# Projection one ahead of the conv fold, block 0 in two-part products, the state row by TensorE, and variances by VectorE's statistics

## The edit

Warm-up has 15 products instead of 20. The vectors come with projection one's weight in one load, behind the first pair of X; LN1's first pair is normalised ahead of everything else, and projection one of pair 0 stands ahead of the conv fold, its result copied out of PSUM. Weights 0 and 1 are split into parts before block 0, and block 0 takes the same three products as the other blocks. GpSimd writes the states into column 0 of zeroed 32-column tiles; eight TensorE products in four column groups sum them with C, before LN2. LN3 and LN4 take mean and variance from bn_stats and bn_aggr. Lines around the edits are reordered on every engine.

```diff
...
 COPIED = (3, 2, 4, 5)
-CENTRED_LATE = (2, 4)
+CENTRED_LATE = (0, 2, 4)
 CHAIN = (5, 0, 6, 0, 0, 0)
-WARM_UP = 20
+WARM_UP = 15
...
             pair(0)
-            sy.dma_start(vec[:], vec_d).then_inc(ld["vec"], 16)
+            sy.dma_start(P1VEC[:], p1_vec_d).then_inc(ld["p1"], 16)
             sy.dma_start(WFOLD[:], wfold_d).then_inc(ld["fold"], 16)
             pair(1)
             sy.dma_start(WGATE[:], wgate_d).then_inc(ld["gate"], 16)
-            sy.dma_start(WP1[:], wp1_d).then_inc(ld["p1"], 16)
...
             ff_weight(0)
+            ff_weight(1)
             sy.wait_ge(rows_zero, 1)
             sy.dma_start(rows[0:NROW - 1], rows_d).then_inc(ld["rows"], 16)
             sy.dma_start(rows[LOW_ROW:LOW_ROW + NROW - 1], rows_d).then_inc(ld["rows"], 16)
             sy.dma_start(CT[:], c_d).then_inc(ld["c"], 16)
-            for i in range(1, NLIN):
+            for i in range(2, NLIN):
...
             def project1(j):
                 if j == 0:
                     pe.wait_ge(ld["p1"], 16)
+                    pe.wait_ge(n_hi, TPP)
+                else:
                     for c in range(KC):
                         pe.wait_ge(x2_done[c], NPAIR)
-                linear_features(lambda m: A[m][:, j * PT:(j + 1) * PT], WP1, H[j]).then_inc(p1_mm, 1)
+                linear_features(lambda m: XA[:, m, :] if j == 0 else A[m][:, 0:PT], WP1, H[j]).then_inc(p1_mm, 1)
...
             def gate_a(j):
                 if j == 0:
                     pe.wait_ge(ld["gate"], 16)
+                    pe.wait_ge(p1_copied, 1)
...
-                if (use, b) == (0, 0):
-                    for i in range(TPP):
-                        for k in range(KC):
-                            pe.wait_ge(n_hi, ln + KC * j + k + 1)
-                            ins = pe.matmul(out[i], H[j][:, k, i * P:(i + 1) * P], WF[0][:, k, :], start=False, stop=(k == KC - 1))
-                        ins.then_inc(a_mm, 1)
-                    return
...
-                if (use, b) == (0, 0):
-                    if j == 0:
-                        pe.wait_ge(wf_done, 2)
-                    for m in range(KC):
-                        for k in range(KC):
-                            pe.wait_ge(g_done, KC * (NPAIR * f + j) + k + 1)
-                            ins = pe.matmul(h_bank(j, m), WF[1][:, k, m * P:(m + 1) * P], G[j][:, k, :],
-                                            start=False, stop=(k == KC - 1), skip_group_check=True)
-                        ins.then_inc(b_mm, 1)
-                    return
...
+            def state_columns():
+
+                pe.wait_ge(state_done, 1)
+                pe.wait_ge(wf_done, 1)
+                for n in range(2 * SC):
+                    g = n % (P // RANK)
+                    ins = pe.matmul(XB[g * RANK:(g + 1) * RANK, 0, :], st[:, n, :], CT[:, n // SC, n % SC, :],
+                                    start=(n < P // RANK), stop=(n >= P // RANK), skip_group_check=True)
+                ins.then_inc(state_mm, 1)
+
             def state_row():
-                pe.wait_ge(x_done, NT + TPP)
                 pe.wait_ge(state_sum, 1)
                 pe.wait_ge(id_zero, 3)
-                pe.matmul(B[1][0:2 * LOW_ROW, 0:D], ones[:], st_out[:], start=True, stop=True).then_inc(lrow_mm, 1)
+                pe.matmul(XB[0:2 * LOW_ROW, 1, :], ones[:], st_out[:], start=True, stop=True).then_inc(lrow_mm, 1)
...
             pe.wait_ge(warm_set, 1)
             for _ in range(WARM_UP):
                 pe.matmul(T[:, 0, 0:P], SQ[:, 0, 0:P], SQ[:, 0, 0:P], start=True, stop=True)
+            pe.wait_ge(consts, 1)
+            turn_norm(LN1, 0)
+            project1(0)
             fold_conv(0)
             fold_conv(1)
-            pe.wait_ge(consts, 1)
-            turn_norm(LN1, 0)
+            turn_norm(LN1, 1)
             fold_conv_bias()
             project2(0)
-            turn_norm(LN1, 1)
+            project2(1)
             gate_a(0)
-            project2(1)
             gate_x(0)
             gate_a(1)
             gate_x(1)
-            project1(0)
             project1(1)
             lora(range(NLO))
             fold_lru(0, 0)
             project3(0)
             lora(range(NLO, NLIN))
             project3(1)
+            state_columns()
             turn_norm(LN2, 0)
             fold_lru(1, 0)
+            state_row()
...
-            state_row()
-            turn_norm(LN3, 0, (1,))
+            turn_norm(LN3, 0)
             for t in tiles(0):
                 lru(t)
-            turn_norm(LN3, 1)
+                turn_norm(LN3, 1, (t,))
...
             def gelu_branch(j):
-                act.wait_ge(p1_mm, NPAIR)
+                act.wait_ge((p1_copied, p1_mm)[j], j + 1)
                 for c in range(KC):
-                    act.activation(X1[j][:, c], A[c][:, j * PT:(j + 1) * PT], ACT.Gelu,
+                    act.activation(X1[j][:, c], X1[j][:, c] if j == 0 else A[c][:, 0:PT], ACT.Gelu,
                                    bias=col(V_BP1, c)).then_inc(x1_done, 1)
...
+            norm_copy(LN1, 0)
+            act.wait_ge(p1_mm, 1)
+            act.activation(X1[0][:], XA[:], ACT.Identity).then_inc(p1_copied, 1)
...
+            gate_tanh_a(0)
             act.wait_ge(logs_done, 1)
             act.activation(small[:, M_LMOD], logs[:, Z_NU], ACT.Exp, scale=-1.0).then_inc(lmod, 1)
-            gate_tanh_a(0)
             gate_tanh_x(0)
...
+            weight_high(0)
             ln_squares(LN2, 0)
             for i in COPIED[2:]:
                 lora_copy(i)
+            weight_high(1)
+            act.wait_ge(state_mm, 1)
+            act.activation(st_out[:], XB[:, 0, :], ACT.Identity).then_inc(state_sum, 1)
             for c in range(KC):
                 h_start_high(LN2, 0, c)
+            lru_row_high()
             ln_squares(LN2, 1)
+            weight_high(2)
...
             ffn_layers(0)
-            ln_squares(LN3, 0, (1,))
-            norm_copy(LN3, 0, (0,))
-            ln_squares(LN3, 1)
-            norm_copy(LN3, 0, (1,))
-            weight_high(0)
-            ln_squares(LN4, 0, (0,))
-            norm_copy(LN3, 1)
-            ln_squares(LN4, 0, (1,))
-            weight_high(1)
+            norm_copy(LN3, 0)
+            norm_copy(LN3, 1, (0,))
             for c in range(KC):
                 h_start_high(LN4, 0, c)
-            ln_squares(LN4, 1)
...
-                if r != LN1:
+                if r == LN2:
                     for t in pair:
                         dve.wait_ge(x_done, NT * (r - 1) + t + 1)
                         dve.tensor_scalar(nmean[:, t:t + 1], xsum[:, t:t + 1], -1.0 / D, None, ALU.mult)
                         dve.tensor_scalar(sbias[:, t:t + 1], xsum[:, t:t + 1], -1.0 / D ** 1.5, math.sqrt(EPS / D), ALU.mult,
                                           ALU.add).then_inc(ln_mean, 1)
                     return
-                dve.wait_ge(ld_x[j], 16)
+                if r == LN1:
+                    dve.wait_ge(ld_x[j], 16)
                 at = []
                 for t in pair:
+                    if r != LN1:
+                        dve.wait_ge(x_done, NT * (r - 1) + t + 1)
                     at.append(step(dve.bn_stats(st6[:, t], X[:, t])))
...
-            def state_rows():
-
-                dve.wait_ge(ld["c"], 16)
-                dve.wait_ge(state_done, 1)
-                yield from lts(st_out[:], CT[:, 0, 0], st[:, 0, 0:1])
-                parts = [(h, k) for h in range(2) for k in range(SC)]
-                for h, k in parts[1:-1]:
-                    yield from lstt(st_out[:], CT[:, h, k], st[:, h, k:k + 1], st_out[:], ALU.mult, ALU.add)
-                dve.scalar_tensor_tensor(out=st_out[:], in0=CT[:, 1, SC - 1], scalar=st[:, 1, SC - 1:SC], in1=st_out[:], op0=ALU.mult,
-                                         op1=ALU.add).then_inc(state_sum, 1)
...
-                    if update == NUPDATE - 1:
+                    if update:
...
+            ln_stats(LN1, 0)
+            ln_norms(LN1, 0)
+            dve.wait_ge(ld["p1"], 16)
             dve.tensor_scalar(gam[:], vec[:, V_GAM * KC:(V_GAM + NBLK) * KC].rearrange("p (v c) -> p v c", c=KC),
                               math.sqrt(D), None, ALU.mult).then_inc(gam_ready, 1)
             link(dve.tensor_scalar(hb[:], vec[:, V_BA * KC:(V_BX + 1) * KC].rearrange("p (v c) -> p v c", c=KC), 0.5, None,
                                    ALU.mult))
             dve.tensor_tensor(b13[:], vec[:, V_B1 * KC:(V_B1 + 1) * KC], vec[:, V_B3 * KC:(V_B3 + 1) * KC], ALU.add).then_inc(bias_sum, 1)
-            for _ in range(7):
+            beside(exp_chain, 4)
...
+            ln_stats(LN1, 1)
+            for _ in range(3):
                 beside(exp_chain, 1)
                 beside(decay_chain, 1)
-            ln_stats(LN1, 0)
-            beside(exp_chain, 2)
-            ln_norms(LN1, 0)
-            ln_stats(LN1, 1)
-            beside(exp_chain, 2)
-            for t in tiles(0):
-                dve.wait_ge(ln_turn, t + 1)
```

(82 more changed lines are left out.)

87 lines of the change are left out of this document (40 added, 47 removed).

## What the kernel has to compute

```python
x = x + attn_a(layernorm(x))       # LN1
x = x + ffn(layernorm(x))          # LN2, use 0 of the feed-forward
x = x + attn_b(layernorm(x))       # LN3, the state-space layer
x = x + ffn(layernorm(x))          # LN4, use 1 of the same weights

def attn_a(x):
    x1 = gelu(x @ Wp1.T + bp1)                                  # projection one
    x2 = relu((x @ Wp2.T + bp2) @ conv_w.T + conv_b)            # the two are folded into one weight
    r, i = sigmoid(x2 @ Wa.T + ba), sigmoid(x2 @ Wx.T + bx)
    a = exp(-8 * softplus(-Lam) * r)
    g = sqrt(1 - a * a) * (i * x2)                              # then h = a * h + g along the tokens
    return (x1 * scan(a, g)) @ Wp3.T + bp3

def attn_b(u):                                                  # 512 states
    lam = exp(-exp(nu_log)) * (cos(exp(theta_log)), sin(exp(theta_log)))
    xn_re = lam_re * x_re - lam_im * x_im + exp(gamma_log) * (u @ B_re.T)
    xn_im = lam_re * x_im + lam_im * x_re + exp(gamma_log) * (u @ B_im.T)
    return 2 * (xn_re @ C_re.T - xn_im @ C_im.T) + u @ D.T

def ffn(x):
    h = x
    for blk in range(3):                                        # w: dequantized 4-bit weight + lora
        y = gelu(layernorm(h @ w[2 * blk].T + b[2 * blk]) * gamma[blk] + beta[blk])
        h = y @ w[2 * blk + 1].T + b[2 * blk + 1] + h
    return h
```

## Baseline

| | before |
|---|---|
| median of 3 runs (lowest to highest) | 110.5 us (110.32 to 112.48) |
| the profiled execution's own time | 110.32 us |
| its span, slowest core | 108.4 us |
| granted TensorE clock | 1.000 on every core |
| TensorE matmul busy | 101.1 us (93%) |
| VectorE busy | 79.3 us (73%) |
| ScalarE busy | 66.6 us (61%) |
| GpSimd busy | 44.7 us (41%) |
| chain that ended last, by engine | PE 72%, DVE 10%, ACT 10%, POOL 4%, issue 2% |

### Profiler output for the unedited kernel

The page is one execution under the profiler, slowest core; times in us unless marked ns, Lnnn a source line. Parts: engine busy times, 40 slices in busy tenths (PEclk is TensorE's granted clock), DMA queues, the critical chain, the costliest instruction groups (busy, mean ns, idle before and its releaser), DMA issues.

```text
span 108.4 us, 1983 instructions; the slowest of 8 cores (107.8 to 108.4 us)
## 1 busy us (share of the span) xinstructions
PE 101.1 (93%) x634; PEld 87.8 (81%) x634; DVE 79.3 (73%) x279; ACT 66.6 (61%) x175; POOL 44.7 (41%) x113
## 2 busy tenths in 40 slices
PE   6999969999999999999999999997988999999890
PEld 6999958888786678889798898865757999999790
DVE  0486934988897698769688995897867779777351
ACT  4101030979971566988898787457478688787700
POOL 6533067878887435040240432243270440342200
PEclk9999999999999999999999999999999999999999
DMA  2999899999600000000000000000000000000112
GB/s 93 180 314 349 296 271 299 291 328 303 247 4 0 0 0 3 6 0 3 0 0 0 6 0 0 0 0 0 0 0 6 0 0 0 0 3 6 48 48 97
DMA packets 3998, 8.68 MB, mean 80 GB/s; under 512 B 586, under 2 KB 1108, under 8 KB 3732
## 3 DMA queue, kind: packets, MB, share of 16 engines
q1 hardware_dynamic: 3988, 8.56, 26.1%
HBM read 8.03 MB, written 0.52 MB: 79 GB/s over the span
## 4 chain that ended last, share of the span: by engine, by line
PE 72%; DVE 10%; ACT 10%; POOL 4%; issue 2%; POOLq 0%; DVEq 0%
PE T L642 7%; PE XA L614 7%; PE T L543 6%; PE BB L568 5%; PE A L347 5%; PE BB L572 4%; PE A L359 4%; PE T L347 3%; ACT NRM L721 3%; DVE X L1274 3%; PE A L463 2%; ACT SQ L791 2%; POOL rstd L911 2%; PE XA L347 2%; PE XA L359 2%; PE A L354 2%
## 5 line engine op out<-in xcount | busy, mean ns | idle before, releaser
L917 POOL TENSOR_TENSOR rstd<-ss,mhalf 128x1 f32<-128x1 f32 x24 | 14.9, 631 | 30.6 <-ACT SQ L791 30.5
L911 POOL TENSOR_TENSOR rstd<-ve,mhalf 128x1 f32<-128x1 f32 x16 | 9.2, 585 | 17.4 <-ACT NRM L721 12.9
L814 ACT ACTIVATE G<-T,vec,gam 128x256 f32<-128x256 f32 x24 | 12.2, 561 | 4.2 <-PE T L543 4.2
L543 PE MATMUL T<-ident,NRM 128*128 128x128 f32 x48 | 9.4, 295 | 1.0 <-ACT NRM L799 0.7
L721 ACT ACTIVATE NRM<-X,sbias 128x256 f32<-128x256 f32 x12 | 6.1, 506 | 6.7 <-DVE sbias L1030 6.5
L1017 DVE CAST GH<-G 128x256 fp32r<-128x256 f32 x20 | 5.9, 293 | 5.1 <-ACT G L814 4.8
L642 PE MATMUL T<-SQ 128*128 128x128 f32 x40 | 7.7, 382 | 1.0 <-DVE SQ L1318 1.0
L543 PEld LDWEIGHTS T<-ident,NRM 128*128 128x128 f32 x48 | 5.0, 140 | 4.4 <-ACT NRM L799 3.8
L642 PEld LDWEIGHTS T<-SQ 128*128 128x128 f32 x40 | 7.5, 294 | 1.0 <-DVE SQ L1318 1.0
L568 PE MATMUL BB<-GH,W 128*128 128x256 f32 x48 | 7.7, 281 | 0.0
L1020 DVE TENSOR_TENSOR GL<-G,GH 128x256 fp32r<-128x256 f32 x20 | 7.5, 417 | 0.0
(11 more groups left out here) (261 smaller groups left out, 288.5 us busy)
## 6 DMA issues: line engine op xcount, KB each, us to landing
QI<-q SPq DMA_DIRECT2D x6, 256.0 KB, 14.0
WF<-scales SPq DMA_DIRECT2D x6, 256.0 KB, 14.0
BN<-lru_b SPq DMA_DIRECT2D x1, 1024.0 KB, 10.5
CT<-lru_c SPq DMA_DIRECT2D x1, 1024.0 KB, 13.2
X<-x SPq DMA_DIRECT2D x2, 256.0 KB, 4.9
WFOLD<-w_fold SPq DMA_DIRECT2D x1, 512.0 KB, 6.3
WGATE<-w_gates SPq DMA_DIRECT2D x1, 512.0 KB, 7.2
WP<-w_p SPq DMA_DIRECT2D x2, 256.0 KB, 8.0
```

Source lines behind the costliest of these rows:

```text
L543: ins = pe.transpose(T[:, c, (t % TPP) * P:(t % TPP + 1) * P], NRM[:, t, c * P:(c + 1) * P], ident[:])
L814: act.activation(G[j][:, c], T[:, c, 0:PT], ACT.Gelu, scale=gam[:, b, c:c + 1], bias=col(V_BET + b, c)).then_inc(g_done, 1)
L911: pool.tensor_tensor(rstd[:, t:t + 1], ve[:, t:t + 1], mhalf[:], ALU.pow).then_inc(ln_rstd, 1)
L917: pool.tensor_tensor(rstd[:, t:t + 1], ss[:, t:t + 1], mhalf[:], ALU.pow).then_inc(ff_rstd, 1)
```

## On the chip

New time over old: 1.062, so slower.

The change made the kernel slower: 117.1 to 117.4 us in the executions in which every core's granted clock was 0.985 or more (its median over all executions was 120.12 us), against a median of 110.43 us before; the ratio is 1.062, 95% interval 1.060 to 1.064. The forecast was 107.9 us.

A forecast was written before the change was run, and what follows sets the result against it. TensorE sets the pace to about 48 us and through the feed-forward blocks, a serial VectorE, ScalarE and GpSimd chain between 62 and 80 us; +1.2 - 0.8 - 3.0 = -2.6 us from 110.5 gives 107.9 us, range 105.8 to 110.1.

The forecast's parts named there:

- Project3 would begin about 1 us earlier: Start: half of projection one moves from TensorE's unbroken chain into time of warm-up and stalls; project3 about 1 us earlier.
- Block 0 would begin 1.2 us later, net: Ahead of block 0: later exponentials start GpSimd near 16.2 us, LN2 roots begin near 37.6; block 0 1.2 us later.
- The case against the forecast: GpSimd's chain and the state product hold block 0 back 3.5 us: about 110.2 us, 111 if the statistics gain nothing.
- the state row's 0.9: LN3 and LN4: two state-row links, 0.89 us, leave the chain; counted as 0.9 us of the 3.0 us.
- Block 0 in parts would give 0.8 us: Block 0: twelve products, 1.43 us, replace 1.73 us; four such pieces give 1.2 us, 0.8 taken as parts await splits.
- The state row and the statistics would give 3.0 us at LN3 and LN4: LN3 and LN4: 0.9 us for the state row and 2.1 us for the rest, 3.0 us gained.
- about as long as nmean, sbias and square: LN3 and LN4: statistics cost VectorE 0.38 + 0.15 + 0.14 us a tile, about the replaced steps' length, less a hop.
- two ScalarE squares ahead of the last GELU: LN3 and LN4: the two ScalarE squares of 0.60 us ahead of the last GELU go.

## Review

### Why the prediction was wrong

**The main cause.** The change put work, or the same work in a poorer order, on the in-order queues of VectorE and, ahead of block 0, of ScalarE too, in three places where other engines wait for it. With all three put back (the kernel after reordered with no work left out, and LN3 and LN4 back on ScalarE's Square) the median span of the cores at clock 0.997 or more was 108.35 us, against 114.1 after and 108.3 before. (a) Ahead of block 0, the first feed-forward block, 3.4 us to ScalarE's first Square there. The exponentials of the logarithms ended 2.3 us later, GpSimd's 21 us of state arithmetic started and ended later, and the LN2 roots behind it began at 38.25 us instead of 35.47; the first residual adds stood behind a whole and a scaled weight; and on ScalarE the high part of weight 2 stood ahead of the Square. With eight steps of the exponentials moved forward the Square came 1.0 us sooner; with the residual adds, ScalarE's squares and the weight splits reordered too (called the reordered kernel from here on) it came at 41.5 us, against 44.7 after and 41.3 before. How much each of these last moves gave was not separated. (b) Weight 5 was made whole one pair later, ScalarE waited 1.33 us for it in front of the norms, and TensorE 1.44; in the reordered kernel, which makes it whole as early as before, the stage from block 1 to block 2 shrank from 9.70 to 8.26 us (8.41 before). (c) LN3 and LN4 by VectorE's statistics: alone, on the kernel before, they made it slower by 2.0% (1.6 to 2.4%), its cores by 2.3 us; taken out of the reordered kernel they gave 1.79 us back; in the change the stage grew by 1.25 us. The rest of the 6.8 us, some 1.5, is a slowest core further above the others, which no run took away. Nothing stood against all that: block 0 in parts gave no time that shows.

**Point by point.**

- *Project3 would begin about 1 us earlier.* Right: 31.07 against 32.00 us. And worth nothing, as LN2 waited for the roots behind GpSimd's states.
- *Block 0 would begin 1.2 us later, net, as GpSimd's states come late.* Right in its mechanism (GpSimd starts near 16.2 us, the roots near 37.6; they were 16.42 and 38.25), wrong in size: 3.4 us to the first Square. The case against the forecast had named 3.5 us for this term. What failed is that only GpSimd was followed. With GpSimd's start mended in the kernel after, 2.2 of the 3.4 us were still there, and went with VectorE's and ScalarE's order: the first residual add at 34.73 instead of 33.14 us, and the Square behind the state row's copy and the high part of weight 2 on ScalarE. The case against the forecast ended at 110.2 us because the other terms stayed in it; by its own terms 3.5 us and no gain at LN3 and LN4 but the state row's 0.9 make 112.3 us, not the 111 it gave.
- *Block 0 in parts would give 0.8 us, as three fp32r products take less than one float32 product.* Nothing of it shows. A product did shrink, from 1.73 to 1.44 us, but from the start of block 0's first product to ScalarE's Square of block 1, second pair, it took 15.21 us instead of 14.81, and 14.89 in the reordered kernel. The stage that begins with the Square is 0.3 us shorter only because that Square came late. TensorE waited 0.88 us for ScalarE's norms there, before 0.21. No run took the parts alone, so what they are worth stays open.
- *The state row and the statistics would give 3.0 us at LN3 and LN4.* This is the step that failed outright: the stage got 1.25 us longer. The prediction said that the statistics last "about as long as nmean, sbias and square", which added durations along one tile and overlooked whose they are: nmean and sbias (0.22 us) were VectorE's and the Square ScalarE's, beside it. Now all 0.83 us are VectorE's (bn_stats alone took 0.44 us, where 0.38 had been read from two back to back), eight times, in a stage in which it was already busy 6.28 of 8 us (72 to 80 us of before). Alone the statistics cost 2.3 us. What the state rows and weight splits gave by leaving the stage was 1.1 us beside the statistics (18.75 against 17.67 us), and 0.55 us without them (16.42 before, 15.87 in the reordered kernel with the squares). It also counted two ScalarE squares ahead of the last GELU, where one stands: the row of 0.60 us is one Square with the read of its accumulator, 0.51 and 0.19 us, overlapping.
- *What no term had:* weight 5, 1.3 us, a line moved by one pair in the diff; and the spread of the cores, 1.5 us.

**The spread.** The time is that of the slowest core, and the new start (half of projection one ahead of the conv fold, the vectors in its load) hangs on when loads land. Timeline of after, cores 2 and 6 (both at clock 1.0), ScalarE's first use of the load that carries the vectors:

```profile
5.17 0.20 ACT L699 ACTIVATE sp<-P1VEC 128x2 f32<-128x2 f32 x1 [3.17 <-DMA P1VEC<-w_p_vectors]
...
6.82 0.20 ACT L699 ACTIVATE sp<-P1VEC 128x2 f32<-128x2 f32 x1 [4.81 <-DMA P1VEC<-w_p_vectors]
```

GpSimd's angles begin at 15.78 and 17.26 us on these two, the first Square is at 44.04 and 45.53, and the spans are 113.6 and 114.8 us. In the kernel before GpSimd's start varied from 13.57 to 14.10 us over all eight cores and the spans from 107.8 to 108.4. There TensorE had warm-up and the conv fold while X landed; that this is what kept the cores together is argued, and no run shows it.

**The clock.** The waits can have a second price. In the kernel before with the new start alone, core 4 got its first pair of X at 7.59 us, the cores 1, 2 and 6 at 3.5 to 4.0, and its TensorE sat idle for 2.67 us ahead of the turn at 9.84 us. Windows of that core (the window and its length, busy us and instructions of TensorE, its weight loads, VectorE, ScalarE and GpSimd, then granted clock, DMA share, GB/s):

```profile
7.00:8.00 1.00, 0.17 (x2) 0.00 (x0) 0.41 (x2) 0.00 (x0) 0.00 (x0) 1.00 0.81 282
8.00:9.00 1.00, 0.00 (x0) 0.00 (x0) 0.75 (x6) 0.41 (x2) 0.31 (x1) 1.00 1.05 393
...
10.00:11.00 1.00, 0.96 (x4) 0.39 (x3) 0.90 (x7) 0.39 (x2) 0.00 (x0) 0.50 1.16 406
...
15.00:16.00 1.00, 1.00 (x4) 0.75 (x3) 0.00 (x0) 0.60 (x1) 0.00 (x0) 0.50 1.15 174
```

From 10 to 16 us the granted clock is 0.50, the 1.2 GHz level, and the core's span is 115.7 us beside 109.8 to 110.1 us of the cores 1, 2 and 6 of the same execution; a part of that is its later loads. On core 5 of that execution it fell to 0.50 at 40 us, behind TensorE's wait of 2.38 us for the LN2 norms, and the span was 111.4 us. The Trainium skill, "TensorE: Matmul & The Clock Gate", Part 1, states that the array's clock is gated by how busy TensorE has been, at half rate when it was idle and at the full 2.4 GHz when it was busy; these windows agree. But core 6 of the same execution had waited 2.39 us at the same LN2 norms and kept 1.000, so a wait of this length does not always bring the fall. In the kernel before TensorE is busy in every microsecond from 5 to 13 and the clock stays at 1.000.

The 0.83 mean clock is another matter, and its cause stays open. At least one core was at 0.85 or less in 7 of 12 executions of after and in 2 of 5 with the new start alone; with the exponentials moved forward, in 6 of 6 of the new start alone and in 4 of 5 of after. On the chip of those experiments it was in none of 7 executions of the kernel before and of 4 with the statistics alone. The two reordered kernels have the new start too, and on the other chip no core of theirs was below 0.955.

### What to carry to other kernels

When work moves between engines, add it up by engine in the stage where it lands, not along the one tile's chain: a step of equal length on the engine that ends the stage is a loss. On an in-order queue a line moved by one position is a change of its own, so for each moved line ask who waits for it next and whether a small, early result (here twelve numbers a partition for GpSimd) feeds a long serial chain elsewhere. And waits at the start can cost more than they last: where a start hangs on loads the cores spread, here by 1.5 us, and the slowest counts; and the clock can fall behind a wait, as on one core here after 2.67 us.

### What the runs showed of the hardware that was not expected

- bn_stats on 128x256 took 0.44 us alone in the LN3/LN4 stage, and bn_aggr 0.18 to 0.19; two bn_stats issued back to back took 0.75 us together.
- Eight float32 products into four 32-column groups (x16 in the records) took 1.07 us together, where projection one's eight float32 products over all 128 columns had taken 3.45 us in the kernel before.
- GpSimd's operations on 128x4 last two to three times as long at some moments. Timeline of after, one line of GpSimd beside three operations of VectorE, of which the first and second have two inputs from SBUF and the third one from SBUF and one from PSUM:

```profile
25.74 0.69 DVE L1212 SCALAR_TENSOR_TENSOR GI<-GI,G 128x512 f32<-128x512 f32 x1
25.86 0.66 POOL L960 TENSOR_SCALAR small<-small 128x4 f32<-128x4 f32 x1
...
30.31 0.42 DVE L1223 TENSOR_TENSOR GI<-GI,GW 128x256 f32<-128x256 f32 x1
30.54 0.27 POOL L960 TENSOR_SCALAR small<-small 128x4 f32<-128x4 f32 x1
...
33.23 0.41 DVE L1167 SCALAR_TENSOR_TENSOR WF<-WF,XB 128x256 f32<-128x256 f32 x1
33.46 0.22 POOL L960 TENSOR_SCALAR small<-small 128x4 f32<-128x4 f32 x1
```

The Trainium skill, "GPSIMD Engine Reference", Specifications, states that GpSimd's SBUF interfaces are shared with VectorE and contend with VectorE instructions that have two SBUF inputs; the first and third pair agree (0.66 against 0.22 us), the second hardly (0.27 us beside two inputs from SBUF), and no run here took the contention away.
